# Another order of a graph's work on three engines, with the gate product issued in four pieces

### What does this kernel compute?

```python
def gnn(x, W, a, beta, mask):          # x: (16, 512, 256), mask: (512, 512)
    h = einsum('bnc,cf->bnf', x, W)
    s1, s2 = h @ a[:F], h @ a[F:]
    e = leaky_relu(s1[:, :, None] + s2[:, None, :], 0.2) * mask[None]
    att = softmax(e, axis=2)
    return elu(einsum('bij,bjf->bif', att, h) + beta * h)

def ffn(x, Wg, bg, W1, b1, W2, b2):    # 8 experts, top 2
    vals, idx = top_k(x @ Wg + bg, 2)
    w = softmax(vals)                  # spread to weights_per_expert
    a, g = split(einsum('bsd,edf->bsef', x, W1) + b1, 2)
    out = einsum('bsef,efd->bsed', silu(a) * g, W2) + b2
    return einsum('bse,bsed->bsd', weights_per_expert, out)

x = x + gnn(layernorm(x), ...)
x = x + ffn(layernorm(x), ...)
```

### What was edited?

Each engine's calls of `step` stand in another order on TensorE, ScalarE and VectorE. `gate` issues the products of one row tile per call, and its four calls are adjacent; `scatter` issues one indirect DMA per call, and its eight calls are adjacent, with the waits ahead of the first alone. The operations are the same.

```diff
--- before.py
+++ after.py
@@ -555,6 +555,18 @@
                     scatter(*G[4], 0)
                 if G[4]:
                     scatter(*G[4], 1)
+                if G[4]:
+                    scatter(*G[4], 2)
+                if G[4]:
+                    scatter(*G[4], 3)
+                if G[4]:
+                    scatter(*G[4], 4)
+                if G[4]:
+                    scatter(*G[4], 5)
+                if G[4]:
+                    scatter(*G[4], 6)
+                if G[4]:
+                    scatter(*G[4], 7)
 
             def scaled_h(q, s):
                 b = 2 * q + s
@@ -574,17 +586,17 @@
                 wait(pool, xn2_done, NI * b)
                 pool.tensor_tensor(rs2[:, :], ve2[:, :], halfs[:, :], ALU.pow).then_inc(rs2_done, 1)
 
-            def scatter(q, s, k):
-                b = 2 * q + s
-
-                pool.wait_ge(slot_done, b + 1)
-                pool.wait_ge(lo_done, b + 1)
-                pool.wait_ge(ed_done, b + 1)
-                pool.nop(nofuse=True)
-                for n in range(NI):
-                    pool.indirect_dma_start(
-                        out=rows_d, out_offset=bass.IndirectOffsetOnAxis(ap=slot[s][:, k * NI + n:k * NI + n + 1], axis=0),
-                        in_=xn2[s][:, n, :], in_offset=None).then_inc(scattered[s], 16)
+            def scatter(q, s, i):
+                b = 2 * q + s
+                if i == 0:
+
+                    pool.wait_ge(slot_done, b + 1)
+                    pool.wait_ge(lo_done, b + 1)
+                    pool.wait_ge(ed_done, b + 1)
+                    pool.nop(nofuse=True)
+                pool.indirect_dma_start(
+                    out=rows_d, out_offset=bass.IndirectOffsetOnAxis(ap=slot[s][:, i:i + 1], axis=0),
+                    in_=xn2[s][:, i % NI, :], in_offset=None).then_inc(scattered[s], 16)
 
             graph_steps(pool, step, tail=2)
 
@@ -619,25 +631,31 @@
                 if m := tile_at(G, 0, 3):
                     attend(*m)
                 if G[4]:
-                    gate(G[4])
+                    gate(G[4], 0)
+                if G[4]:
+                    gate(G[4], 1)
+                if G[4]:
+                    gate(G[4], 2)
+                if G[4]:
+                    gate(G[4], 3)
+                if G[0]:
+                    transpose_x(G[0])
+                if m := tile_at(G, 1, 3):
+                    attend(*m)
                 if m := tile_at(G, 1, 2):
                     transpose_p(*m)
-                if m := tile_at(G, 1, 3):
-                    attend(*m)
-                if G[0]:
-                    transpose_x(G[0])
-                if m := tile_at(G, 2, 2):
-                    transpose_p(*m)
-                if G[4] and not late(G):
-                    ranks(G[4], rank_ps[0])
-                if G[4] and late(G):
-                    ranks(G[4], rank_ps[1])
-                if m := tile_at(G, 2, 3):
-                    attend(*m)
                 if G[0]:
                     project(G[0], 0)
                 if G[0]:
                     project(G[0], 1)
+                if G[4] and late(G):
+                    ranks(G[4], rank_ps[1])
+                if G[4] and not late(G):
+                    ranks(G[4], rank_ps[0])
+                if m := tile_at(G, 2, 3):
+                    attend(*m)
+                if m := tile_at(G, 2, 2):
+                    transpose_p(*m)
                 if m := tile_at(G, 3, 2):
                     transpose_p(*m)
                 if G[0]:
@@ -721,19 +739,20 @@
                         i_ = pe.transpose(bank[k][:, n * P:(n + 1) * P], xn2f[:, n, k * P:(k + 1) * P], idf[:, :])
                     i_.then_inc(t2_done, 1)
 
-            def gate(back):
+            def gate(back, n):
                 q, s = back
                 b = 2 * q + s
-                pe.wait_ge(x2T_sb, KC * b + KC)
-                if isinstance(b, int) and b == 0:
-                    pe.wait_ge(rest_in, 16 * REST)
-
-                pe.wait_ge(h_sb, min(NI * (b + 4), NI * B) if isinstance(b, int) else NI * (b + 4))
-                for n in range(NI):
-                    for k in range(KC):
-                        i_ = pe.matmul(gate_ps[:, n * E:(n + 1) * E], x2T[:, k, n * P:(n + 1) * P], wg[:, k, :],
-                                       start=(k == 0), stop=(k == KC - 1))
-                i_.then_inc(gate_done, 1)
+                if n == 0:
+                    pe.wait_ge(x2T_sb, KC * b + KC)
+                    if isinstance(b, int) and b == 0:
+                        pe.wait_ge(rest_in, 16 * REST)
+
+                    pe.wait_ge(h_sb, min(NI * (b + 4), NI * B) if isinstance(b, int) else NI * (b + 4))
+                for k in range(KC):
+                    i_ = pe.matmul(gate_ps[:, n * E:(n + 1) * E], x2T[:, k, n * P:(n + 1) * P], wg[:, k, :],
+                                   start=(k == 0), stop=(k == KC - 1))
+                if n == NI - 1:
+                    i_.then_inc(gate_done, 1)
 
             def ranks(back, ps):
 
@@ -833,54 +852,54 @@
             sc.dma_start(betat[:, :], gbeta.partition_broadcast(P)).then_inc(gnn_in, 16)
 
             def step(G):
+                if m := tile_at(G, 0, 2):
+                    probs_t(*m)
                 if G[1]:
                     plus_s1(G[1], 1)
                 for u in weight_units(G)[0:1]:
                     weights_high(u)
                 if m := tile_at(G, 0, 1):
                     probs(*m)
-                if m := tile_at(G, 0, 2):
-                    probs_t(*m)
+                if G[0]:
+                    evict_xT(*G[0])
                 if G[1]:
                     plus_s1(G[1], 2)
                 if m := tile_at(G, 1, 1):
                     probs(*m)
+                if G[4]:
+                    gap_exp(*G[4])
                 if m := tile_at(G, 1, 2):
                     probs_t(*m)
-                if G[1]:
-                    plus_s1(G[1], 3)
                 for u in weight_units(G)[1:2]:
                     weights_high(u)
-                if G[4]:
-                    gap_exp(*G[4])
-                if G[0]:
-                    evict_xT(*G[0])
-                if m := tile_at(G, 2, 2):
-                    probs_t(*m)
+                if G[1]:
+                    plus_s1(G[1], 3)
+                for u in weight_units(G)[2:3]:
+                    weights_high(u)
                 if m := tile_at(G, 2, 1):
                     probs(*m)
                 if G[3]:
                     normalise_x1(*G[3])
                 if G[0]:
                     evict_h(*G[0], 0)
+                if m := tile_at(G, 2, 2):
+                    probs_t(*m)
                 if G[0]:
                     evict_h(*G[0], 1)
-                for u in weight_units(G)[2:3]:
-                    weights_high(u)
-                if m := tile_at(G, 3, 1):
-                    probs(*m)
                 if G[3]:
                     rows_high(*G[3])
                 if G[0]:
                     evict_h(*G[0], 2)
+                if m := tile_at(G, 3, 1):
+                    probs(*m)
+                for u in weight_units(G)[3:4]:
+                    weights_high(u)
                 if G[0]:
                     evict_h(*G[0], 3)
                 if G[2]:
                     exp_z(*G[2])
                 if m := tile_at(G, 3, 2):
                     probs_t(*m)
-                for u in weight_units(G)[3:4]:
-                    weights_high(u)
                 if G[0]:
                     plus_s1(G[0], 0)
                 if G[3]:
@@ -1069,36 +1088,34 @@
                     scores(G[1], 0)
                 if G[1]:
                     negate(G[1], 0)
-                if G[1]:
-                    leaky(G[1], 1)
                 if m := tile_at(G, 1, 4):
                     attended(*m)
                 if G[4]:
                     logits(G[4])
+                if G[1]:
+                    leaky(G[1], 1)
+                if G[4]:
+                    maxima(G[4])
+                if G[1]:
+                    scores(G[1], 1)
+                if G[4]:
+                    experts(G[4])
                 if G[3]:
                     moments2_end(*G[3])
-                if G[4]:
-                    maxima(G[4])
+                if G[1]:
+                    negate(G[1], 1)
+                if G[4]:
+                    choices(G[4])
                 for u in weight_units(G)[0:1]:
                     weights_low(u)
                 if G[1]:
-                    scores(G[1], 1)
-                if G[1]:
-                    negate(G[1], 1)
-                if G[4]:
-                    experts(G[4])
-                if G[4]:
-                    choices(G[4])
+                    leaky(G[1], 2)
                 if G[4]:
                     one_hots(G[4])
                 if m := tile_at(G, 2, 4):
                     attended(*m)
                 if G[4]:
                     chosen(G[4])
-                if G[1]:
-                    leaky(G[1], 2)
```

(46 more changed lines are left out.)

### What does the profiler show before the change?

The page is one execution under the profiler, slowest core; times in us unless marked ns, Lnnn a source line. Parts: engine busy times, 40 slices in busy tenths (PEclk is TensorE's granted clock), DMA queues, the critical chain, the costliest instruction groups (busy, mean ns, idle before and its releaser), DMA issues. The chain is left out here.

```text
span 950.8 us, 28434 instructions
## 1 busy us (share of the span) xinstructions
PE 853.4 (90%) x6798; PEld 752.8 (79%) x6799; DVE 673.5 (71%) x2358; ACT 556.8 (59%) x1179; POOL 440.2 (46%) x373
## 2 busy tenths in 40 slices
PE   3588799999999851999999999999999999999994
PEld 3466688888888741888888888888888888888883
DVE  4799989988899943666666666666666666666663
ACT  3788788778778640555555555555555555555552
POOL 4112677667666774133434343434333333333334
PEclk8799999999999965999999999999999999999998
DMA  8932544334433325244444444444444445454552
GB/s 292 325 115 100 190 169 155 122 111 172 156 117 117 140 102 179 47 68 67 67 67 67 66 68 66 69 67 68 67 67 67 67 66 68 66 71 65 71 65 34
DMA packets 137967, 98.03 MB, mean 103 GB/s; under 512 B 101136, under 2 KB 123984, under 8 KB 137808
## 3 DMA queue, kind: packets, MB, share of 16 engines
q1 hardware_dynamic: 110928, 61.75, 24.7%
q0 software_dynamic: 26592, 35.67, 21.4%
q10 hardware_dynamic: 416, 0.26, 0.1%
HBM read 32.33 MB, written 46.70 MB: 83 GB/s over the span
## 5 line engine op out<-in xcount | busy, mean ns | idle before, releaser
L600 POOL DMA_INDIRECT out_dram<-ys,tok x142 | 221.2, 1558 | 355.2 <-DVE ys L1377 320.1
L787 PE MATMUL bank<-xsT,w1h 128*128 128x256 f16 x2272 | 342.7, 274 | 16.7 <-DMA xsT<-expert_rows 16.7
L992 ACT ACTIVATE sil<-bank,b1T 128x256 f32<-128x256 f32 x284 | 134.5, 473 | 216.0 <-PE bank L787 182.9
L787 PEld LDWEIGHTS bank<-xsT,w1h 128*128 x2272 | 223.0, 98 | 43.3 <-issue 16.8
L1345 DVE SCALAR_TENSOR_TENSOR act<-bank,b1S,sil 128x256 f32<-128x256 f32 x284 | 137.3, 484 | 147.7 <-ACT sil L992 135.1
L787 PE MATMUL bank<-xsT,w1l 128*128 128x256 f16 x1136 | 217.8, 274 | 0.0
L585 POOL DMA_INDIRECT expert_rows<-xn,slot x128 | 144.8, 1131 | 47.8 <-issue 39.9
L800 PE MATMUL bank<-w2h,ah 128*128 x568 | 154.8, 273 | 0.0
L800 PE MATMUL bank<-w2l,ah 128*128 x568 | 154.8, 273 | 0.0
L800 PE MATMUL bank<-w2h,al 128*128 x568 | 154.8, 273 | 0.0
L709 PE MATMUL bank<-hs,pT 128*128 128x257 f32 x512 | 129.5, 398 | 10.6 <-DVE zb L1210 10.5
(11 more groups left out here) (135 smaller groups left out, 1067.8 us busy)
## 6 DMA issues: line engine op xcount, KB each, us to landing
xt<-in_x_dram SPq DMA_DIRECT2D x16, 512.0 KB, 5.3
xr<-in_x_dram SPq DMA_DIRECT2D x16, 512.0 KB, 3.6
out_dram<-xr SPq DMA_DIRECT2D x16, 512.0 KB
w1h<-in_L_ffn_W_dram SPq DMA_DIRECT2D x7, 512.0 KB, 7.9
w1l<-in_L_ffn_W_dram SPq DMA_DIRECT2D x7, 512.0 KB, 4.2
expert_rows<-pad SPq DMA_DIRECT2D x9, 260.0 KB, 2.8
out_dram<-ys,tok POOLq DMA_INDIRECT x142, 3.8
expert_rows<-xn,slot POOLq DMA_INDIRECT x128
```

Of the source, the lines that this page charges most:

```text
L600: pool.indirect_dma_start(out=acc_d, out_offset=bass.IndirectOffsetOnAxis(ap=tok[s][:, j:j + 1], axis=0), in_=ys[s][:, j, :], in_offset=No ...
L787: i_ = pe.matmul(o, w[:, e * KC + k, f:f + P], xsT[s][:, h * KC + k, :], start=(n_ == 0), stop=(n_ == 3 * KC - 1))
L992: act_(sil[m % 2][:, :], bank[2 + m][:, 0:T], ACT.Silu, bias=b1T[:, bass.ds(e * MT + m, 1)], scale=1.0 / (SX * SW)).then_inc(sil_done, 1)
```

### How long did it take before?

| | before |
|---|---|
| median of three runs | 952.95 us |
| the profiled execution | 952.55 us |
| its span | 950.8 us |
| TensorE busy (matmuls) | 853.4 us |
| VectorE busy | 673.5 us |
| ScalarE busy | 556.8 us |
| GpSimd busy | 440.2 us |

### What happened to the run time?

Faster: a run takes 1.2% less time than it did.

| | before | after |
|---|---|---|
| median | 952.71 us (951.86 to 954.28, 4 runs) | 940.99 us (940.29 to 942.96, 4 runs) |
| ratio to before, 95% interval | | 0.9879 (0.9867 to 0.9891) |
| span of the profiled execution | 950.8 us | 938.5 us |

A forecast was written before the change was run, and what follows sets the result against it. It took TensorE and VectorE, both nearly full, to bound the steady graph phase, with only waits able to shrink. 952.95 us less 10 for waits and 2 for the clock gave 941 us, range 930 to 954.

The forecast's parts named there:

- Only waits can shrink, since TensorE and VectorE are both nearly full: Graph phase, 100 to 330 us: no operation goes away; TensorE 18.1 and VectorE 18.7 us busy of 20.
- The new order fills these waits: Graph phase: transposes of x and earlier bank emptying cover waits of 0.9 us (TensorE's two) and 1.2 us (VectorE) a period.
- The shift comes earlier, so ScalarE can evict h in time: Graph phase: layer norm's earlier shift lets ScalarE evict h before TensorE's third projection, which had waited 6.9 us in all.
- 11.8 periods times 0.85 us, 10 us: Graph phase, 100 to 330 us: periods of 19.5 us, each regaining 0.85 us of waits, 10 us together.
- 2 us from the clock: TensorE in the graph phase: one or two stretches at a lowered clock after a wait avoided, worth 2 us.
- The weight steps give nothing, as VectorE is full there: Early steps where weights are split: VectorE alone full, 19.8 us of 20, so no gain.
- The last graphs give nothing: End of the graph phase: bound by VectorE and by latency, so no gain.
- The gate in four pieces and the scatter call by call change nothing: Gate product and scatter in the graph phase: cutting them has no effect, since the pieces stay adjacent.
- The forecast of 12: Whole kernel: 10 us from waits and 2 us from the clock, taking 952.95 to 941 us.

### Why was the prediction right in its number and not in its mechanism?

The main cause of the 1.2%: on VectorE, the shift of the second layer norm (`shift2`) comes earlier, now ahead of the next graph's four moments, 1.40 us of work. Behind it hang, on ScalarE, the four normalisations (2.08 us) and then the first eviction of h, for which TensorE's third projection waits. From the shift to the next graph's gate product it is 9.88 to 9.90 us in each of nine steady graphs, before and after, and the shift comes 8.97 us after the gate product on average before and 7.93 after: that is the gain of 1.03 us a graph. With that call moved up alone in the kernel before, nine steady graphs took 160.56 us, from 169.72, and the kernel 947.31 us. There the call passed a leaky pass and a score too, 2.5 us in all; no run moved it past the moments alone. That the whole change has nearly the same 160.41 us is luck, since the moved call alone still had two falls of the clock and was faster between them (17.46 us a graph against 17.82). Nearly all of the other 6 us to 940.99 are the first steps, where that kernel lost 2.5 us and the change gained 3.45.

- **Only waits can shrink, since TensorE and VectorE are both nearly full.** Held: TensorE's busy time in a steady stretch of 20 us rose from 18.13 to 18.84 us, its work for one graph being the same.
- **"The new order fills these waits": the transposes of x ahead of the attention product, and the bank emptied before the leaky pass.** This step failed. The waits did fill (7.4 to 0.7 us on TensorE, 10.2 to 0.8 on VectorE), but they didn't set the period. With these two moves alone the kernel took 951.69 us, and the wait turned up at the ranks instead, 14.2 us for the choice of experts. With the shift moved alone, TensorE's wait for the bank grew to 11.3 us while the period fell from 18.86 to 17.84.
- **The shift comes earlier, so ScalarE can evict h in time.** This was a half-sentence behind the failed step, and is the main cause; its effect was read wrongly, though. The wait for the eviction was to go and went from 6.9 to 14.9 us, since TensorE now reaches the third projection 9.5 us after the gate product, before 10.7 in a period without a clock fall, and GpSimd, still issuing scatters, holds the shift 1.21 us in each of the nine periods. The gain lies in the shift itself, and with it the whole loop, coming 1.03 us sooner.
- **11.8 periods times 0.85 us, 10 us.** Too high. The period of 19.5 us was one with a fall of the clock; the mean of nine was 18.86. Without the falls the steady part gave 6.6 us, 0.73 a period over nine periods.
- **2 us from the clock.** 2.7 us by the excess of the four periods with a fall, in which the shift came 0.5 to 1.0 us later. That they were longer for this reason is read from the rows; no kernel changed the clock alone.
- **The weight steps give nothing, as VectorE is full there.** Wrong: 3.45 us were won by the third gate product, nearly all in the first 45 us. VectorE is full from 60 to 100 us, but earlier it had waited for ScalarE's high parts of the weights, rows that the prediction didn't weigh. In the first 60 us these waits are 7.7 us before and 2.9 after. With VectorE's order put back they are 2.7, and the first gate product comes at 80.64 us (83.79 before, 80.98 after), so most of the start is won by TensorE's and ScalarE's new orders; which of the two does it is not shown. Timeline of before, and of after, where ScalarE has these parts ready:

```profile
24.29 1.23 DVE L1146 SCALAR_TENSOR_TENSOR w1l<-w1l,w1h 128x1024 f16<-128x1024 f32 x1 [3.77 <-ACT w2h L950]
...
42.48 1.23 DVE L1146 SCALAR_TENSOR_TENSOR w1l<-w1l,w1h 128x1024 f16<-128x1024 f32 x1 [2.57 <-ACT w2h L950]
```

```profile
21.97 1.19 DVE L1165 SCALAR_TENSOR_TENSOR w1l<-w1l,w1h 128x1024 f16<-128x1024 f32 x1
...
38.73 1.22 DVE L1165 SCALAR_TENSOR_TENSOR w1l<-w1l,w1h 128x1024 f16<-128x1024 f32 x1
```

- **The last graphs give nothing.** They lost 1.03 us; the expert phase, whose order is unchanged, was 0.57 us shorter.
- **The gate in four pieces and the scatter call by call change nothing.** With them, and the new orders of TensorE and ScalarE, but VectorE's old one, a period without a clock fall took 18.60 us, before 18.55; they weren't run alone.

The sum is 3.45 + 9.31 - 1.03 + 0.57 = 12.3 us between the two spans. The forecast of 12 was hit by luck, because an overestimate of 10 for the waits (6.6) was made good by the first steps, forecast as zero.

TensorE's and ScalarE's new orders, with VectorE's old one, bring nothing to the steady graphs (18.87 us a period, before 18.86), and 2.13 us at the start (the third gate product at 123.61). But neither fits the other's old order, with VectorE's new one beside them: with TensorE's order put back the kernel took 987.26 us, with ScalarE's put back 1034.33. In that last one ScalarE waits 77.8 us in 230 for transposed tiles. The Trainium skill says in "PSUM — Partial Sum Buffer", section "Engine vs sequencer instructions", that the queues of ScalarE, VectorE and GpSimd are strictly first in, first out, and that matmuls start in program order; these waits agree, since ScalarE stood still for a tile while an eviction for which TensorE waited, 26.2 us in all, lay behind it.

### What carries over to other kernels?

In a software pipeline over in-order queues, the longest waits in the list need not be those that set the period: follow the short instruction behind which another engine's long work hangs, and ask what stands ahead of it in its queue. If the time from that instruction to the end of the period is the same in every period (9.9 us here), what delays it is the first candidate for what sets the pace. A 0.15 us instruction behind 2.5 us of work that it didn't need cost 9 us in nine graphs here, and moving that call alone was worth 5 of 953 us. Orders of two engines that hand tiles to each other are best changed together, and a moved call should be looked at in the first steps too, where its producer may be late.

### What did the runs show of the hardware?

TensorE's granted clock fell to the lower of its levels though the engine had been 95% busy (5.21 of 5.50 us) and its matmuls had waited 0.48 us just before; the four falls of the nine periods came 37.6, 37.7 and 37.8 us apart. After, whose waits lie elsewhere, had none there. What decides it stays open: in the kernel with the shift moved alone a wait of 0.50 us before the same product, at 131.11 us, was followed by no fall. The Trainium skill calls the throttled clock the default that activity releases ("TensorE: Matmul & The Clock Gate", "What's actually happening"); the return to 1.00 from 245.5 us on, with TensorE busy throughout, agrees.

In the kernel with the shift moved alone, periods with a fall lasted 19.15 and 19.16 us and those without 16.97 to 17.69, so there a fall costs more, about 1.7 us, than the 0.5 to 1.0 us of before. In the kernel before, TensorE was busy 18.50 us in a period with a fall and 16.99 in one without, and other waits took up part of the 1.5 us.
